# Gate's first tiles by slices, two buffers of low-rank rows, and low-rank rows inside the last W2 tile

### What does this kernel compute?

```python
def layer(x):
    s = silu(x @ w_gate.T)                       # 11008 columns
    s = s with the 5504 entries of smallest |s| of each row set to 0
    x = layernorm(x + (s * (x @ w_up.T)) @ w_down.T)
    # every linear below: x @ tile(wq, (1, 4)).T + 0.5 * (x @ A.T) @ B.T, rank 2
    gate, up = silu(qlora(x, w1q, a1, b1)), qlora(x, w3q, a3, b3)
    return layernorm(x + qlora(gate * up, w2q, a2, b2))
```

### What does the change do?

1. The first four gate tiles come in eight slices, each beside its x slice, and the panels of the ring begin with tile 4; two of them may be loaded once half of the first four tiles is used up.
2. The 32 masks of a segment are made beside the first 47 tiles, two at every three, not one beside each of the first 32.
3. `ar` has two buffers, and each is loaded in the middle of the block before. The first five w1/w3 tiles are loaded during the third segment.
4. In the last block, VectorE norms two tiles at once and makes their `xfb` ahead of their dot products.
5. The last W2 tile, which held 64 rows twice, now holds them once with the low-rank rows behind them; six matmuls with a matrix `fold` of zeros and ones put both together, and ScalarE copies the result to `hf`.

```diff
 HB = D // N
 PIECE = 8
-W2P = [(0, 6), (6, 6), (12, 6), (18, 5)]
+W2P = [(0, 6), (6, 6), (12, 6), (18, 4)]
...
-    w2 = nc.dram_tensor("w2", [HB, 128, JF + 1, N], F32, kind="ExternalInput").ap()
+    w2 = nc.dram_tensor("w2", [HB, 128, JF, N], F32, kind="ExternalInput").ap()
...
 
-    panels = ([("G", it) for it in range(IT)] + [("U", n) for n in range(IT)]
...
             qring = sb(st, "qring", [128, QS, W13B], BF16)
...
+            with ExitStack() as st2:
+                ar_even = sb(st2, "ar_even", [128, 4, N], F32)
...
+        wslot = wring[:].rearrange("p w (h c) -> p (w h) c", h=2)
...
+            with ExitStack() as st2:
+                fold = sb(st2, "fold", [128, 2, 128], BF16)
...
+        ar = [ar_even, ar_odd]
...
+        def norms(n, t):
+            return 5 + t if n else t // 2 + 1
+
+        MASK_AT = {64 * s + (3 * m) // 2: 32 * s + m for s in range(2) for m in range(32)}
...
-                h.wait_ge(d_x[c], 16)
-                for it in range(4):
-                    if c == 0:
-                        h.wait_ge(d_w[it], 16)
+                h.wait_ge(d_x[c], 32)
+                for it in range(HP):
                     for hf_ in range(2):
                         u = at[("G", it, hf_)]
                         for kc in range(4 * c, 4 * c + 4):
-                            mm = h.matmul(bank(u)[:], wring[:, it, kc * 128:(kc + 1) * 128],
+                            k = kc % 16
+                            mm = h.matmul(bank(u)[:], wslot[:, 4 * (c // 4) + it, k * 128:(k + 1) * 128],
                                           xtb[:, kc, hf_ * N:(hf_ + 1) * N],
                                           start=(kc == 0), stop=(kc == KC - 1))
                         if c == 7:
                             mm.then_inc(p_unit, 1)
-
-            for it in range(4, IT):
+                        elif c == 3 and it == HP - 1 and hf_ == 1:
+                            mm.then_inc(p_slice, 1)
+
+            for it in range(HP, IT):
                 w = p_at[("G", it)]
                 h.wait_ge(d_w[w % 4], w_landed(w))
...
-                h.wait_ge(v_xa, 4 * g + 4)
+                h.wait_ge(v_xa, 8 * g + 8)
...
+            def fold_last():
+                for hf_ in range(2):
+                    if hf_ == 0:
+                        h.wait_ge(a_qs, len(q_order))
+                        h.wait_ge(v_h, len(q_order))
+                    h.wait_ge(a_xa2, 4 * hf_ + 4)
+                    to = banks[4 + hf_][:]
+                    a, b = hf_ * N, (hf_ + 1) * N
+                    h.matmul(to, fold[:, 0, :], hb[:, (JF - 1) % 2, 0, a:b], start=True, stop=False)
+                    h.matmul(to, fold[:, 0, :], hb[:, (JF - 1) % 2, 1, a:b], start=False, stop=False)
+                    h.matmul(to, fold[:, 1, :], xa2sb[:, a:b], start=False, stop=True).then_inc(p_fold, 1)
...
                             h.wait_ge(v_hf, fold_at[(JF - 2, t // 4)] + 1)
                         if k == JF - 1:
-                            h.wait_ge(v_hf, fold_at[(JF - 1, t // 4)] + 1)
-                        if k == JF:
-                            h.wait_ge(a_xa2, 4 * (t // 4 + 1))
+                            h.wait_ge(a_hf, t // 4 + 1)
+                    if b == 0 and t == 3 and k == W2P[2][0]:
+                        fold_last()
+                    if b == 0 and t == 4 and k == 0:
+                        h.wait_ge(a_hf, 2)
                     if b == 0 and t >= 6 and k == 0:
                         h.wait_ge(a_xa2, 8)
-                    return (hf[:, k, t * 128:(t + 1) * 128] if k < JF
-                            else xa2sb[:, t * 128:(t + 1) * 128])
+                    return hf[:, k, t * 128:(t + 1) * 128]
...
+                        if t % 2:
+                            root(0, t - 1, 2)
...
+            for hf_ in range(2):
+                h.wait_ge(p_fold, hf_ + 1)
+                h.copy(hf[:, JF - 1, hf_ * N:(hf_ + 1) * N], banks[4 + hf_][:]).then_inc(a_hf, 1)
...
+            def norm(n, t, w, total, total_sq):
+                c = slice(t, t + w)
+                h.tensor_reduce(ssum[:, n, c], total[:, c, :], axis=AX.X, op=ALU.add).then_inc(v_step, 1)
                 settle()
...
+                h.wait_ge(a_sq, 64 * n + 64 - TT + t + w)
+                h.tensor_reduce(ssum[:, n, c], total_sq[:, c, :], axis=AX.X, op=ALU.add).then_inc(v_step, 1)
                 settle()
                 h.scalar_tensor_tensor(var[:, n, c], ssum[:, n, c], 1.0 / D, msq[:, n, c],
                                        op0=ALU.mult, op1=ALU.subtract).then_inc(v_var, 1)
...
+            def add_r(k):
+                seg, (b, t) = k // 64, divmod(k % 64, TT)
+                h.wait_ge(p_unit, at[("D", seg, b, t)] + 1)
+                h.wait_ge(d_rin[k % 4], 16 * (k // 4 + 1))
+                room_for_r(k)
+                here = bank(at[("D", seg, b, t)])
+                if seg < 2:
+                    h.tensor_tensor(ro[:, k % 4, :], rin[:, k % 4, :], here[:], op=ALU.add).then_inc(v_r, 1)
+                    return
+                h.scalar_tensor_tensor(ro[:, k % 4, :], rin[:, k % 4, :], 1.0, here[:],
+                                       op0=ALU.mult, op1=ALU.add, accum_out=rs[:, t, b:b + 1]).then_inc(v_r, 1)
+                h.wait_ge(v_r, k + 1)
+                x4 = xff[:, t, b % 2, :]
+                if b < 2:
+                    h.tensor_copy(x4, ro[:, k % 4, :]).then_inc(v_step, 1)
+                else:
+                    h.tensor_tensor(x4, x4, ro[:, k % 4, :], op=ALU.add).then_inc(v_step, 1)
+                settle()
+
+            def dot(k):
+                b, t = divmod(k % 64, TT)
+                for c in range(4):
+                    o = h.scalar_tensor_tensor(djunk[:], ro[:, k % 4, :], 1.0, ar[b % 2][:, c, :],
+                                               op0=ALU.mult, op1=ALU.mult,
+                                               accum_out=dots[:, t, c, b:b + 1])
+                    if c < 3:
+                        o.then_inc(v_step, 1)
+                        settle()
+                o.then_inc(v_dot, 1)
+                h.wait_ge(v_dot, k - 2 * 64 + 1)
+
+            def lowrank_input(t):
+                h.tensor_reduce(d4[:, t:t + 2, :], dots[:, t:t + 2, :, :], axis=AX.X, op=ALU.add).then_inc(v_step, 1)
+                settle()
+                for i in range(2):
+                    h.scalar_tensor_tensor(a4[:, i, :], asum[:, 0, :], m1[:, 0, t + i:t + i + 1], d4[:, t + i, :],
+                                           op0=ALU.mult, op1=ALU.subtract).then_inc(v_step, 1)
+                settle()
                 settle()
                 if t == 4:
                     h.wait_ge(p_unit, at[("TA", 0)] + 1)
                 for i in range(2):
-                    o = h.tensor_scalar(xab[:, t % 4, 2 * i:2 * i + 2, 0:2],
-                                        asum[:, 1, :].rearrange("p (c r) -> p c r", r=2), rstd[:, 0, c], -0.5,
-                                        op0=ALU.mult, op1=ALU.mult)
-                    if i == 0:
-                        o.then_inc(v_step, 1)
-                        settle()
-                o.then_inc(v_xa, 1)
-
+                    for j in range(2):
+                        h.tensor_scalar(xab[:, (t + i) % 4, 2 * j:2 * j + 2, 0:2],
+                                        a4[:, i, :].rearrange("p (c r) -> p c r", r=2),
+                                        rstd[:, 0, t + i:t + i + 1], -0.5,
+                                        op0=ALU.mult, op1=ALU.mult).then_inc(v_xa, 1)
 
...
-                if seg < 2 and k % 64 < 32:
-                    mask(32 * seg + k % 64)
+                if k in MASK_AT:
+                    mask(MASK_AT[k])
                 if k == 2 * 64 - 1:
                     h.memset(xa2sb[:], 0.0).then_inc(v_step, 1)
                     settle()
-                u = at[("D", seg, b, t)]
                 if seg == 2 and t == 0:
 
-                    h.wait_ge(d_ar, 16 * (b + 1))
-                    h.tensor_reduce(asum[:, 1 if b else 0, :], ar[:], axis=AX.X, op=ALU.add).then_inc(v_step, 1)
+                    h.wait_ge(d_ar[b % 2], 16 * (b // 2 + 1))
+                    h.tensor_reduce(asum[:, 1 if b else 0, :], ar[b % 2][:], axis=AX.X, op=ALU.add).then_inc(v_step, 1)
                     settle()
                     if b:
                         h.tensor_add(asum[:, 0, :], asum[:, 0, :], asum[:, 1, :]).then_inc(v_step, 1)
                         settle()
-                h.wait_ge(p_unit, u + 1)
-                h.wait_ge(d_rin[k % 4], 16 * (k // 4 + 1))
-                room_for_r(k)
+                add_r(k)
                 if seg < 2:
-                    h.tensor_tensor(ro[:, k % 4, :], rin[:, k % 4, :], bank(u)[:], op=ALU.add).then_inc(v_r, 1)
-                else:
-                    h.scalar_tensor_tensor(ro[:, k % 4, :], rin[:, k % 4, :], 1.0, bank(u)[:],
-                                           op0=ALU.mult, op1=ALU.add,
```

(163 more changed lines are left out.)

2 lines of the change are left out of this document (removed).

### What did one profiled run look like?

One profiled execution on the slowest core, in us unless ns is written; L12 is line 12 of the kernel. 1 busy time (PEld: TensorE's weight loads), 2 busy tenths in 40 slices (PEclk: granted clock), 3 DMA queues, 4 the chain that ended last, 5 costly groups with the idle time before them and its releaser, 6 DMA issues.

```text
span 4727.7 us, 56005 instructions; the slowest of 8 cores (4719.6 to 4727.7 us)
## 1 busy us (share of the span) xinstructions
PE 4565.0 (97%) x21328; PEld 2042.2 (43%) x21328; DVE 1750.5 (37%) x2722; ACT 1121.4 (24%) x1082; POOL 207.5 (4%) x392
## 2 busy tenths in 40 slices
PE   6999999999989999999998999999997899999997
PEld 2444444444434444444443444444443344444443
DVE  0111111111189979981123222113665533332113
ACT  0111111111188859860000000000110211111113
POOL 0000000000000000000000000000000000000000
PEclk9999999999999999999999999999998999999998
DMA  9766666666755575555559989768888454445647
GB/s 147 152 128 135 131 132 133 142 136 134 187 130 113 119 198 113 118 117 126 111 133 241 226 207 228 186 149 159 168 175 163 96 95 80 77 79 86 142 73 192
DMA packets 251895, 668.90 MB, mean 141 GB/s; under 512 B 27120, under 2 KB 68080, under 8 KB 218352
## 3 DMA queue, kind: packets, MB, share of 16 engines
q0 software_dynamic: 58800, 353.83, 44.5%
q1 hardware_dynamic: 164032, 238.61, 17.1%
q10 hardware_dynamic: 28800, 72.89, 4.2%
HBM read 867.52 MB, written 151.52 MB: 216 GB/s over the span
## 4 chain that ended last, share of the span: by engine, by line
PE 81%; DVE 9%; DMA 6%; issue 2%; ACT 0%; DVEq 0%; SPq 0%; another core or an unknown queue 0%; POOL 0%; ACTq 0%; POOLq 0%
PE bank L409 28%; PE bank L370 24%; PE bank L392 15%; PE bank L482 6%; PE bank L486 6%; DVE jd L687 6%; DMA tok<-ktok 2%; DMA qin<-qscr 1%; PE bank L357 1%; DMA xtb<-xT 1%; DVE djunk L897 1%; DMA ar<-a 1%; DMA rin<-xn 1%; PE bank L468 1%; DVE qo L761 0%
## 5 line engine op out<-in xcount | busy, mean ns | idle before, releaser
L392 PE MATMUL bank<-xtb,wring 128*128 128x512 bf16 x5504 | 1197.1, 381 | 23.4 <-DVE qo L761 23.4
L370 PE MATMUL bank<-xtb,wring 128*128 128x512 bf16 x5248 | 1134.5, 379 | 4.0 <-DMA wring<-wg 4.0
L392 PEld LDWEIGHTS bank<-xtb,wring 128*128 128x128 bf16 x5504 | 540.2, 98 | 680.5 <-issue 37.3
L370 PEld LDWEIGHTS bank<-xtb,wring 128*128 128x128 bf16 x5248 | 513.9, 98 | 624.7 <-issue 6.8
L565 ACT ACTIVATE ja<-tok,thr 128x6272 int8<-128x6272 f16 x120 | 662.7, 5522 | 192.9 <-DMA tok<-ktok 90.0
L687 DVE TENSOR_SCALAR_CACHE_REDUCE jd<-tok,thr 128x4736 uint8<-128x4736 f16 x120 | 616.9, 5140 | 59.6 <-DMA tok<-ktok 59.4
L409 PE MATMUL bank<-wring,pc 128*128 128x512 bf16 x2048 | 448.3, 382 | 6.7 <-DMA wring<-wd 6.7
L409 PE MATMUL bank<-wring,pb 128*128 128x512 bf16 x2048 | 442.2, 379 | 0.0
L670 DVE CAST sst<-gs 128x512 bf16<-128x512 f32 x172 | 74.8, 435 | 972.7 <-ACT gs L536 961.8
L582 ACT ACTIVATE ajunk<-ro 128x512 bf16<-128x512 f32 x64 | 40.3, 630 | 1538.7 <-DVE ro L886 1538.7
L486 PE MATMUL bank<-xf,qring 128*128 128x512 bf16 x1376 | 327.3, 381 | 5.7 <-ACT xf L599 5.7
(11 more groups left out here) (111 smaller groups left out, 1876.9 us busy)
## 6 DMA issues: line engine op xcount, KB each, us to landing
wring<-wg POOLq DMA_DIRECT2D x86, 1024.0 KB, 9.1
wring<-wu POOLq DMA_DIRECT2D x86, 1024.0 KB, 8.6
wring<-wd POOLq DMA_DIRECT2D x80, 1024.0 KB, 12.6
qring<-w POOLq DMA_DIRECT2D x86, 576.0 KB, 6.5
rscr<-ro ACTq DMA_DIRECT2D x192, 256.0 KB, 8.4
rin<-rscr SPq DMA_DIRECT2D x128, 256.0 KB, 9.9
sscr<-sst SPq DMA_DIRECT2D x86, 256.0 KB, 8.6
kscr<-kst SPq DMA_DIRECT2D x86, 256.0 KB, 8.9
```

The source lines that it names most:

```text
L370: mm = h.matmul(bank(u)[:], wring[:, w % 4, kc * 128:(kc + 1) * 128], xtb[:, kc, hf_ * N:(hf_ + 1) * N], start=(kc == 0), stop=(kc == KC - 1))
L392: mm = h.matmul(bank(u)[:], wring[:, w % 4, kc * 128:(kc + 1) * 128], xtb[:, kc, hf_ * N:(hf_ + 1) * N], start=(kc == 0), stop=(kc == KC - 1))
```

### What were the times without the change?

| | |
|---|---|
| time, median of 3 runs | 4727.13 us |
| profiled execution, span of the slowest core | 4727.7 us |
| cores, shortest to longest span | 4719.6 to 4727.7 us |
| TensorE matmul busy | 4565.0 us (97%) |
| VectorE, ScalarE busy | 1750.5 us (37%), 1121.4 us (24%) |
| panel loads of gate, up, w_down | 1,024 KB each in SBUF, 86, 86 and 80 of them; 8 x slices of 1,024 KB |
| chain that ended last | TensorE 81%, VectorE 9%, DMA 6% |

### Did it help?

New time over old: 0.9849, so faster.

The changed kernel takes 4656.01 us (median) against 4727.12 us: ratio 0.9849, 95% interval 0.9831 to 0.9866, so 71 us less. Once more, beside an experiment: 4664.79 us, ratio 0.9860 (0.9838 to 0.9883).

The account below looks back on a forecast made before the run. TensorE was taken to bound the kernel, busy 4565.0 of 4727.7 us, so only its waits and matmuls could be won. Terms of 9, 11, 33 and 11 us sum to 64 us: 4663 us, range 4645 to 4686 us.

Parts of the forecast that it names:

- the start: Start of the kernel, first gate tiles in slices: first tiles end near 90 us, against 99.8 us; worth 9 us.
- the last block: Last block of the down projection: with two buffers the 36.2 us wait for xfb is gone; worth 33 us.
- VectorE's step: Last block of the down projection: VectorE needs about 16 us per pair, against TensorE's 15.4 us.
- The first segment of the down projection: First third of the down projection: masks spread over 48 tiles, against TensorE's 13.2 us wait for ro; worth 11 us.
- One reason given: First third of the down projection: DMA engines 97% busy at 245 GB/s; spreading moves a third of the mask traffic out.
- the step that failed: Start: with DMA engines full at 169 GB/s, all twelve MB land and the last slice lands near 82 us.
- W2: W2 stage: 64 matmuls go, 13.6 us; six come, and the last block runs at VectorE's pace; worth 11 us.
- The strongest way to slower: Start: short rows at a third of today's rate, first tiles 160 us later, kernel about 4820 us; slower by over 2% 0.01.

### Why was the prediction right, and which of its terms were mis-sized?

4663 us was forecast, 4656 us measured, 71 us less than before (4664.8 in a second set of runs). The direction and the sum held; of four terms one held, one was mis-sized by most of its value, and two came out larger. In the stage medians the start came out 5 us short and the last block 12 us over, so that the sum is so close is in part luck.

**Main cause.** The low-rank rows `ar` of the down projection's third segment had one buffer, which could be loaded only when VectorE was through with the block before. VectorE stood still 126.1 us for these loads over eight blocks in the kernel before; TensorE paid only at the last one, where VectorE's wait was 30.4 us and TensorE, which needs the normed tiles `xfb` for its transposes, waited 36.2 us (29.2 to 39.7 over the cores). Given two buffers and nothing else, the kernel before took 27 us less (ratio 0.9943, 0.9926 to 0.9960), and its third segment 464.3 us, not 491.4. With the loads put back behind the block before, in the changed kernel, 38 to 43 us were lost, 24 us of them in the third segment of the median core. No other part is worth as much.

What made the last wait so long is in part read from the traces. Five loads of w1/w3 tiles, 576 KB each, were asked for 14 us ahead of the last `ar`, which then took 30.2 us to land, 20.8 to 30.2 over the eight cores. In the changed kernel with late loads of `ar`, where the five had been asked for in earlier blocks, the last `ar` took 10.2 to 13.6 us, and TensorE waited 10.9 to 23.8 us for `xfb`. So the change took away two things here, the late load and the five loads beside it. No run moved the five alone, so their share of the 36.2 us is not shown. With `ar` loaded early they hardly matter to this stage: it took 464.3 us with the five in the last block and 463.5 us with the five earlier, with VectorE's dot products ahead of its norms in both (one tile at a time in the first, two in the second).

**The last block.** The prediction gave the last block 33 us, with a wait of some 4 us for the first `xfb` and 3 us at the start of w1/w3. Measured: 38.6 us in the third segment and 6.2 us in w1/w3, 45 in all. The mechanism was right, the size low by a quarter. Nor do 33 us follow from its own terms: 36.2 us of waiting less 4 for the first `xfb`, 3 for the pairs behind it and 3 at the start of w1/w3 leaves 26, so 7 us had no stated source. VectorE's step was well sized: from the first pair's `xfb` to the second's it took 15.7 us, with 16 forecast. (The 0.81 us given for a dot product is the distance from one to the next; the instruction itself takes 0.69 us.) The waits that stay are smaller than thought (0.8 us for `xfb`, 0.8 to 3.9 over the cores, and 2.4 us for `hb`): on the profiled core a wait of 4.9 us for a w_down panel and slower matmuls behind it (47 in 12.01 us) bring TensorE to its first transpose only at 3615.8 us, when VectorE is ready.

The prediction also counted waits alone, while the granted clock was 0.81 over the last block before and 0.97 after, and the wait of 5.7 us for ScalarE's copy of `xf` early in w1/w3 is gone. The Trainium skill ("TensorE: Matmul & The Clock Gate", Part 1) says that a gate halves the array's clock when it has been idle; this trace agrees, with 32 matmuls in 8.98 us behind the wait of 28.8 us and the next 32 in 7.07 us.

Of the 38.6 us, norms ahead of dot products bring 10.7, of which w1/w3 pays 1 to 3: with the dot products put first again the third segment took 463.5 us and w1/w3 653.5. With the 27.1 us of the two buffers alone that makes 37.8 of the 38.6.

**The first segment of the down projection.** 11 us were forecast for masks spread over 47 tiles, 15.2 us came in the first profile. With the masks put back beside the first 32 tiles the segment took 319.7 us again (319.1 in the kernel before). With them spread it took 304 to 312 us on the median core of four kernels: worth 8 to 16 us, and 11 lies in it. What the first profile shows beyond the 13.2 us of waiting is the clock: 0.80 in the 13.3 us behind the wait, with 50 matmuls in them, and 1.00 after the change. One reason given did not show: the DMA engines were no emptier (245 GB/s at a share of 0.98, against 237 at 0.97). What fell on the profiled core is VectorE's wait for the mask rows `qin`, from 58.9 to 30.7 us in the segment's first 144 us, with 22 masks asked for there and not 26, while eleven more loads and stores of the running sum were asked for.

**The start: the step that failed.** "The last slice lands near 82 us", so the first tiles would end near 90 us: 9 us. They ended at 98.7 us on the profiled core against 99.8 us, 3.6 us in the medians. The first slice came at 16.4 us, not at 14, and the engines were as full as before; but the prediction took all twelve MB to land at 169 GB/s, the rate of one stretch of 25 us, with nothing else on the way and nothing needed behind them. Timeline of TensorE, kernel after:

```profile
16.43 8.45 PE L373 MATMUL bank<-xtb,wring 128*128 128x512 bf16 x32 [16.43 <-DMA xtb<-xT]
...
80.03 7.07 PE L373 MATMUL bank<-xtb,wring 128*128 128x512 bf16 x31 [0.75 <-DMA xtb<-xT]
90.10 8.75 PE L373 MATMUL bank<-xtb,wring 128*128 128x512 bf16 x31 [3.00 <-DMA xtb<-xT]
98.69 31.68 PE L388 MATMUL bank<-xtb,wring 128*128 128x512 bf16 x143
```

The last slice landed at 90.0 us there, and at 89.6 to 93.3 us over the cores. Two panels of 1,024 KB each, released by the fourth slice, were asked for at 54.5 us and shared the engines with the last slices. With these panels asked for at 88 to 92 us instead, the last slice landed at 87.2 to 89.9 us: some 2 to 4 us earlier, and still 5 to 8 us behind the forecast. The larger part of the miss is the rate: on one core the first slice landed at 17.3 us and the last at 89.0, so the 11.0 MB between took 72 us, 154 GB/s, where 169 GB/s would have taken 65.

And with the panels so late, tile 4 was waited for: the ordinary matmuls began 0.7 us earlier in the medians than in a kernel with the same start but for this. So whichever comes first, TensorE can't go on before some 13.6 MB are there. The Trainium skill ("DMA: Bandwidth & Descriptors", Two DMAs through the same engine are not ordered) says that "Nothing at all orders DMAs across the 16 engines"; the landings on the profiled core agree, where the weights of the seventh slice landed at 69.8 us and the x rows of the sixth, asked for just before them, at 70.5 us. TensorE paid besides with eight waits for one: 32 matmuls took up to 9.71 us, not 7.07.

**W2.** 11 us forecast, 11.6 measured in the stage. The 64 matmuls with `xa2sb` are gone, and six took their place without a wait behind them (timeline of TensorE, kernel after):

```profile
4326.40 0.38 PE L539 MATMUL bank<-xa2sb,fold 128*128 128x512 bf16 x1
...
4327.05 0.38 PE L539 MATMUL bank<-xa2sb,fold 128*128 128x512 bf16 x1
4327.27 23.91 PE L427 MATMUL bank<-wring,hf 128*128 128x512 bf16 x108
```

No run took this part alone, so the split of these 11.6 us is read from the traces only. But the stage took 348.4 and 346.1 us in the two kernels with the old last tile, and 334.9 to 336.8 us in the five with the new one whose eight cores can be read: 9 to 14 us.

The strongest way to slower was that the slices' short rows would bring the transfers to a third of their rate: they moved 160 GB/s with the panels kept away, and 165 to 166 with them, against 165 to 167 before.

### What carries over to other kernels?

An engine may wait for over a hundred microseconds at no cost and still be the bottleneck at the one place where the busiest engine needs it: look at its backlog when that place comes, and give the buffer that it waits for a second copy first. Look too at what else is asked for just ahead of the load that it waits for. When a start is cut into slices, count all bytes that must land before the busiest engine can run on freely, the next whole panel among them, and not only the time of the first slice. Add the slower matmuls after a wait to the wait itself.

### What had not been expected of the hardware

- The load of the low-rank rows took 30.2 us in the last block of the kernel before (20.8 to 30.2 over the cores), and 11.5 us at the median of the eight loads. Beside it ran five loads of w1/w3 tiles; where these had come earlier, in the changed kernel with `ar` loaded late, it took 10.2 to 13.6 us. They are not the only thing that can slow it: in the kernel before the first of the eight loads took 26.5 us on the profiled core with none of them beside it. The DMA engines were full during both (a share of 1.00 and 1.01), and at 0.77 during the second load, which took 11.5 us.
- The first segment's wait for `ro` differs between cores of one run by up to 15 us (303.9 to 319.3 us in the changed kernel with gate tiles 4 and 5 asked for later), while the second segment takes 442.0 us on every core.
- On the profiled core of the changed kernel, after waits of only 2.7 to 4.3 us at the start the next 32 matmuls took 8.7 to 9.7 us, and after 0.8 to 1.7 us they took 7.07 us.
